# ViT block: attention on diagonal 32x32 array tiles, q and k turned by VectorE block transposes, output token-major, loop shorter by two stages

**Profiler page.** How to read it: one execution, slowest core, us unless ns; L and a number is a source line. 1 busy time by engine, 2 the same in 40 slices (tenths; PEclk the granted TensorE clock), 3 DMA queues, 4 the chain that set the end, 5 groups by cost and what they waited for, 6 DMA issues and landing times.

```text
span 162.1 us, 2692 instructions
## 1 busy us (share of the span) xinstructions
PE 136.3 (84%) x777; PEld 86.2 (53%) x782; DVE 120.4 (74%) x392; ACT 85.3 (53%) x179; POOL 83.0 (51%) x116
## 2 busy tenths in 40 slices
PE   0498999799999978998997999999999778987460
PEld 0347358688888934665454655555545534433330
DVE  2144379877888779965865789988989895898953
ACT  3105201747224362396537746759586964679530
POOL 7300018767677637970014535547486693456621
PEclk9999999999999999999999999999999995569655
DMA  4999369400000000000000000000000000000021
GB/s 115 225 343 307 115 90 287 102 0 0 0 2 4 0 0 0 0 2 0 0 4 2 0 0 4 0 0 4 0 2 0 6 0 0 0 26 24 24 73 49
DMA packets 6111, 7.34 MB, mean 45 GB/s; under 512 B 1745, under 2 KB 4593, under 8 KB 6098
## 3 DMA queue, kind: packets, MB, share of 16 engines
q1 hardware_dynamic: 5778, 6.69, 14.2%
q0 software_dynamic: 96, 0.20, 0.8%
q10 hardware_dynamic: 224, 0.30, 0.8%
HBM read 6.39 MB, written 0.79 MB: 44 GB/s over the span
## 4 chain that ended last, share of the span: by engine, by line
PE 46%; DVE 26%; issue 9%; ACT 8%; DMA 4%; POOL 3%; SPq 0%; POOLq 0%; DVEq 0%; ACTq 0%
PE ps L1167 12%; DMA tokw_a<-in_L_tok_W_dram 4%; PE ps L1186 3%; PE ps L1220 3%; POOL st L241 2%; DVE qk L634 2%; ACT xT L414 2%; PE ps L1262 2%; PE ps L1272 2%; PE ps L1219 2%; PE ps L1241 2%; DVE wabs L643 2%; DVE e_qk L632 2%; PE ps L1199 2%; DVE st L612 2%
## 5 line engine op out<-in xcount | busy, mean ns | idle before, releaser
L265 POOL TENSOR_TENSOR RO<-VO,neg_half 128x12 f32<-128x12 f32 x8 | 18.4, 2298 | 24.9 <-DVE VO L807 24.9
L1167 PE MATMUL ps<-xT,x_in 128*128 128x512 f32 x48 | 25.0, 612 | 1.9 <-ACT xT L414 1.9
L332 ACT COPY xT<-ps 128x512 f32<-128x512 f32 x9 | 9.3, 1100 | 18.6 <-PE ps L976 18.6
L752 DVE TENSOR_TENSOR xT<-ps,mask 128x512 f32<-128x512 f32 x24 | 16.4, 685 | 3.5 <-PE ps L1167 3.1
L1020 PE MATMUL ps<-tokwT,xT 128*128 128x192 f32 x96 | 17.1, 328 | 0.0
L414 ACT COPY xT<-ps 32x384 f32<-32x384 f32 x32 | 15.0, 468 | 3.6 <-PE ps L1129 2.8
L1020 PEld LDWEIGHTS ps<-tokwT,xT 128*128 128x128 f32 x96 | 15.4, 190 | 0.9 <-issue 0.9
L278 POOL TENSOR_TENSOR x_in<-x_in,gout_bc 128x512 f32<-128x512 f32 x8 | 10.2, 1269 | 9.6 <-ACT x_in L468 7.6
L241 POOL TENSOR_TENSOR st<-st,neg_half 128x1 f32<-128x1 f32 x8 | 4.3, 542 | 20.3 <-DVE st L614 20.3
L976 PE MATMUL ps<-ident,x_re 128*128 128x128 f32 x48 | 9.0, 349 | 6.7 <-DVE x_re L556 6.2
L353 ACT ACTIVATE e_qk<-ps,cst,h 128x384 f32<-128x384 f32 x8 | 5.3, 668 | 15.3 <-PE ps L1045 15.3
(11 more groups left out here) (201 smaller groups left out, 354.2 us busy)
## 6 DMA issues: line engine op xcount, KB each, us to landing
x_in<-in_x_dram SPq DMA_DIRECT2D x6, 512.0 KB, 7.1
win_s<-in_L_ffn_w_in_dram SPq DMA_DIRECT2D x1, 768.0 KB, 8.1
out_dram<-y SPq DMA_DIRECT2D x8, 96.0 KB, 1.6
tokw_a<-in_L_tok_W_dram SPq DMA_DIRECT2D x1, 384.0 KB, 6.8
wq_a<-in_L_attn_Wqkv_dram SPq DMA_DIRECT2D x1, 288.0 KB, 3.8
wout_a<-in_L_ffn_w_out_dram SPq DMA_DIRECT2D x1, 256.0 KB, 6.4
gout_bc<-in_L_ffn_g_out_dram SPq DMA_DIRECT2D x1, 256.0 KB, 5.0
tokw_b<-in_L_tok_W_dram ACTq DMA_DIRECT2D x1, 192.0 KB, 3.5
```

The lines of the kernel that those rows point to most:

```text
L265: g.tensor_tensor(RO[:, t % 2, :], VO[:, t % 2, :], neg_half[:], ALU.pow).then_inc(s["ro"], 1)
L332: a.copy(xT[:, g, k, :].rearrange("p (n w) -> p w n", w=GRID), ps[:, k % 2, :].rearrange("p (w n) -> p w n", w=GRID)).then_inc(s["xt_act"], 1)
L752: v.tensor_tensor(pT[:, t % 2, cc * 4 * P:(cc + 1) * 4 * P].rearrange("p (j n) -> p j n", j=4), ps[:, (0, 1, 0)[cc], :].rearrange("p (j n) ...
L1167: m.matmul(ps[:, bank, :], kT[:, t % 2, cc * P:(cc + 1) * P], qB[:, t % 2, cc * 4 * P:(cc + 1) * 4 * P], start=True, stop=True).then_inc(s ...
```

**Old kernel.**

| | value |
|---|---|
| median of 3 executions | 164.56 us |
| the three | 159.78, 164.76, 164.56 us |
| span of the profiled execution | 162.1 us |
| mean granted TensorE clock | 0.935 |
| busy share | PE 84%, DVE 74%, ACT 53%, POOL 51% |

**Reference program.**

```python
q_f = (jax.nn.elu(q) + 1.0).reshape(B, L, H, d)
k_f = (jax.nn.elu(k) + 1.0).reshape(B, L, H, d)
v_f = v.reshape(B, L, H, d)
kv_gated = jnp.einsum('blhd,blhe->blhde', k_f, v_f) * (1.0 + gate)[..., None, None]
kv_states = jnp.cumsum(kv_gated, axis=1)
z_states = jnp.cumsum(k_f, axis=1)
out_num = jnp.einsum('blhd,blhde->blhe', q_f, kv_states)
den = jnp.sum(q_f * z_states, axis=-1, keepdims=True) + 1e-06
out = _ln(out_num / den, mn_w, mn_b)
attn_out = out.reshape(B, L, D)
return (attn_out @ Wproj + bproj, gate)
```

**Change tried.**

- q and k features are written into a two-tile buffer with 48 columns for each head (16 used), zeroed once. `turn_qk` on VectorE transposes it in 32x32 blocks, q as six blocks with each head's rows and zeros, k as pairs of heads; this runs in the first loop, one iteration after `features`. TensorE's turns of q and k, ScalarE's `q_evac`, VectorE's `k_evac` and the zeroing of one tile of qk per iteration on GpSimd go.
- Scores are computed only within blocks of 32 tokens: 24 products of 32 rows x 64 columns a tile, where there were 3 of 128 rows x 512. They lie on the diagonal 32x32 tiles of the array. The mask is one 128x384 operation a tile where it was three of 128x512.
- `attend` has 48 products of 32 rows x 17 columns a tile where it had 12 of 128 x 128, and writes bank 7 with tokens on the partitions. `o_evac` and `turn_o` go. `attend` itself now waits for `an_done` of the tile before.
- The loop has 9 instead of 11 iterations beyond the tiles: attention of tile t lies in iteration t, everything behind it two iterations earlier than before. The order of the other steps on the engines is as it was.

```diff
-    DEPTH = 11
+    DEPTH = 9
-        qk = sb("qk", [P, TILES, 2 * H * HP])
+        qk = sb("qk", [P, 2, 2 * H * HS])
+        qT, kT = sb("qT", [P, TILES, H * HP]), sb("kT", [P, TILES, D])
...
             def o_square(t):
-                act.wait_ge(s["ot_mm"], t + 1)
+                act.wait_ge(s["pv_mm"], t + 1)
...
+            def turn_qk(t):
+
+                dve.wait_ge(s["qk_done"], t + 1)
+                q = qk[:, t % 2, 0:H * HS].rearrange("p (b w) -> p b w", b=NB)[:, :, 0:2 * HP]
+                k = qk[:, t % 2, H * HS:2 * H * HS].rearrange("p (b j w) -> p b j w", b=NB, j=2)[:, :, :, 0:DH]
+                v.transpose(qT[:, t, :].rearrange("p (b w) -> p b w", b=NB), q)
+                v.transpose(kT[:, t, :].rearrange("p (b j w) -> p b j w", b=NB, j=2), k).then_inc(s["qk_turned"], 1)
...
+            def mask_scores(t):
+
+                dve.wait_ge(s["s_mm"], t + 1)
+                if t == 0:
+                    need("mask32")
                 if t >= 2:
                     dve.wait_ge(s["pv_mm"], t - 1)
+                v.tensor_tensor(heads(pT[:, t % 2, :], H), heads(ps[:, 0, 0:H * HP], H),
+                                mask32[:].unsqueeze(1).to_broadcast([P, H, HP]), ALU.mult).then_inc(s["p_done"], 1)
...
+            def scores(t):
+
+                pe.wait_ge(s["qk_turned"], t + 1)
+                if t == 0:
+                    pe.wait_ge(s["silu"], 1)
                 if t >= 1:
+                    pe.wait_ge(s["p_done"], t)
+                for b in range(NB):
+                    for j in range(P // HP):
+                        r = slice(HP * j, HP * (j + 1))
+                        ins = m.matmul(ps[r, 0, b * 2 * HP:(b + 1) * 2 * HP], kT[r, t, b * HP:(b + 1) * HP],
+                                       qT[r, t, b * 2 * HP:(b + 1) * 2 * HP], start=True, stop=True)
+                ins.then_inc(s["s_mm"], 1)
...
             def attend(t):
+                pe.wait_ge(s["p_done"], t + 1)
                 if t % TPH == 0:
                     pe.wait_ge(s["gate_done"], t // TPH + 1)
 
                 if t >= 1:
-                    pe.wait_ge(s["oT_ev"], t)
...
+                    pe.wait_ge(s["an_done"], t)
...
                 for hd in range(H):
...
+                    for j in range(P // HP):
+                        r = slice(HP * j, HP * (j + 1))
+                        ins = m.matmul(ps[r, 7, hd * HP:hd * HP + DH + 1], pT[r, t % 2, hd * HP:(hd + 1) * HP],
+                                       vaug[r, t, hd * HP:hd * HP + DH + 1], start=True, stop=True)
                 ins.then_inc(s["pv_mm"], 1)
```

The new orders in the second loop, TensorE and ScalarE:

```diff
             for i in range(TILES + DEPTH):
...
+                if i < TILES:
+                    attend(i)
+                if i + 1 < TILES:
+                    scores(i + 1)
                 if 0 <= i - 3 < TILES:
+                    turn_xq(i - 3)
+                if 0 <= i - 1 < TILES:
+                    turn_an(i - 1)
+                if 0 <= i - 7 < TILES:
+                    ffn_out(i - 7)
+                if 0 <= i - 1 < TILES:
+                    project(i - 1)
...
                 if 0 <= i - 3 < TILES:
+                    quant_in(i - 3)
+                    xq_evac(i - 3)
                 if 0 <= i - 6 < TILES:
+                    quant_mid(i - 6)
+                if 0 <= i - 1 < TILES:
+                    an_evac(i - 1)
+                if i < TILES:
+                    o_square(i)
```

More of the change, by code:

```diff
@@ L37, in vit_block @@
     HP = 32
+    HS = 48
+    NB = H // 2
     HC = H // 4
@@ L81, in vit_block @@
         wp_a, wp_b = sb("wp_a", [P, D]), sb("wp_b", [DR, D])
-        mask = sb("mask", [P, P])
+        mask, mask32 = sb("mask", [P, P]), sb("mask32", [P, HP])
         wps_a, wps_b = sb("wps_a", [P, D]), sb("wps_b", [DR, D])
@@ L155, in vit_block @@
         s = {n: sem("s_" + n) for n in names}
-        for n in ("s_mm", "p_done"):
-            s[n] = [sem(f"s_{n}{cc}") for cc in range(HC)]
         def heads(ap, n):
@@ L303, in _ @@
             for i in range(TILES + DEPTH):
+                if 0 <= i - 2 < TILES:
+                    block_rstd(i - 2)
+                if 0 <= i - 9 < TILES:
+                    last_rstd(i - 9)
                 if 0 <= i - 4 < TILES:
[L305 to L313, removed]
+                    gain_mid(i - 4)
+                if i < TILES:
+                    head_rstd(i)
+                if 0 <= i - 4 < TILES:
+                    mid_rstd(i - 4)
         @block.scalar
@@ L425, in o_square @@
                              scale=EPS_LN ** 0.5).then_inc(s["sq_done"], 1)
[L427 to L431, removed]
             def an_evac(t):
@@ L477, in _ @@
             gate_tables(0)
-            q_evac(0)
             gate_params(0)
@@ L483, in _ @@
             gate_end(0)
-            q_evac(1)
             for i in range(TILES + DEPTH):
[L486 to L493, removed]
                 if 0 <= i - 3 < TILES:
-                    an_evac(i - 3)
-                if 0 <= i - 2 < TILES:
-                    o_square(i - 2)
+                    quant_in(i - 3)
+                    xq_evac(i - 3)
                 if 0 <= i - 6 < TILES:
[L499 to L507, removed]
+                    quant_mid(i - 6)
[3 more added lines that the diff above has]
+                    o_square(i)
+                if 0 <= i - 4 < TILES:
+                    mid_square(i - 4)
+                if 0 <= i - 3 < TILES:
+                    swish(i - 3)
+                if 0 <= i - 6 < TILES:
+                    z_evac(i - 6)
+                if i == 0:
                     gate_sin(1)
                     weight_evac(1)
-                if i == 3:
+                if i == 1:
                     gate_end(1)
@@ L632, in features @@
                 link(v.tensor_scalar(e, e, 1.0, None, ALU.min))
-                dve.wait_ge(s["qk_zero"], max(t, 1))
-                v.scalar_tensor_tensor(out=heads(qk[:, t, :], 2 * H)[:, :, 0:DH],
+                if t == 0:
+                    dve.wait_ge(s["qk_zero"], 1)
+                if t >= 2:
+                    dve.wait_ge(s["qk_turned"], t - 1)
+                v.scalar_tensor_tensor(out=heads(qk[:, t % 2, :], 2 * H)[:, :, 0:DH],
                                        in0=heads(ps[:, 6 + t % 2, 0:QK], 2 * H),
@@ L696, in _ @@
                     v.tensor_tensor(attnb_bc[:], ps[:, 0, 0:D], bproj_bc[:], ALU.add).then_inc(s["attnb"], 1)
+                if 0 <= i - 3:
+                    turn_qk(i - 3)
                 if 0 <= i - 2:
@@ L719, in _ @@
                     link(v.tensor_scalar(temp_bc[:], temp_bc[:], 0.5, None, ALU.mult))
+            turn_qk(TILES - 1)
             def gate_b(g):
@@ L736, in gate_c, with mask_blocks @@
                                 ALU.mult).then_inc(s["gate_done"], 1)
[L738 to L747, removed]
+            def mask_blocks():
+                dve.wait_ge(s["const"], 2)
+                for j in range(P // HP):
+                    r = slice(HP * j, HP * (j + 1))
+                    ins = v.tensor_copy(mask32[r, :], mask[r, HP * j:HP * (j + 1)])
+                tick(ins, "mask32")
+            def mask_scores(t):
+                dve.wait_ge(s["s_mm"], t + 1)
                 if t == 0:
-                    dve.wait_ge(s["const"], 2)
+                    need("mask32")
                 if t >= 2:
                     dve.wait_ge(s["pv_mm"], t - 1)
[L752 to L756, removed]
+                v.tensor_tensor(heads(pT[:, t % 2, :], H), heads(ps[:, 0, 0:H * HP], H),
+                                mask32[:].unsqueeze(1).to_broadcast([P, H, HP]), ALU.mult).then_inc(s["p_done"], 1)
+            mask_blocks()
             gate_a(0)
-            mask_scores(0, 0)
+            mask_scores(0)
             dve.wait_ge(s["wt_mm"], 1)
@@ L896, in _ @@
             for i in range(TILES + DEPTH):
[L897 to L906, removed]
-                if 0 <= i - 4 < TILES:
-                    max_in(i - 4)
@@ L937, in _ @@
[L937 to L946, removed]
-                if 0 <= i - 10 < TILES:
-                    last_var(i - 10)
-                if 0 <= i - 3 < TILES:
-                    gain_in(i - 3)
-                    attn_meansq(i - 3)
+                if 0 <= i - 8 < TILES:
+                    last_add(i - 8)
@@ new lines, in _ @@
+                if 0 <= i - 1 < TILES:
+                    head_norm(i - 1)
+                if 0 <= i - 4 < TILES:
+                    swiglu(i - 4)
+                if i + 1 < TILES:
+                    mask_scores(i + 1)
+                if 0 <= i - 2 < TILES:
+                    max_in(i - 2)
+                if 0 <= i - 5 < TILES:
+                    max_mid(i - 5)
+                if 0 <= i - 2 < TILES:
+                    scale_in_a(i - 2)
+                if i < TILES:
+                    head_var(i)
@@ new lines, in _ @@
+                if 0 <= i - 8 < TILES:
+                    last_bn(i - 8)
+                if 0 <= i - 2 < TILES:
+                    scale_in_b(i - 2)
```

(172 more changed lines are left out.)

53 lines of the change are left out of this document (5 added, 48 removed).

**After the run.** New time over old: 1.192, so slower.

The kernel now takes 191.7 us (median of 4 executions, 189.9 to 195.8) where before it took 162.3 us (median of 4, 159.8 to 164.8). The ratio is 1.192 with a 95% interval of 1.181 to 1.204. The profiled execution is the slowest of the four, 195.8 us with a span of 194.0 us; the other three had mean clocks of 0.678 to 0.693, so all four ran most of their time at the low clock.

A forecast was written before the change was run, and what follows sets the result against it. TensorE paced the second loop before; now a loop through bank 7 would bound it: seven intervals of 63.5 instead of 46.3 us, +17, with first loop net about zero and tail unchanged, giving 181 us, range 167 to 199.

The forecast's parts named there:

- The loop through the bank: Second loop: attend waits until head_norm frees bank 7; 9.4 us around, first interval 7, seven intervals 63.5 instead of 46.3 us.
- Price of the small products: Second loop: 144 weight-load and product pairs a tile at 33 ns each; attend 3.2 us, scores 1.6.
- pairs cost half, 16 ns, so the whole takes 160 us: Second loop: pairs on four diagonal tiles overlap, interval falls to 7 us, shorter start helps; chance of faster 0.12.
- The route of the loop: Second loop: from attend through scores, turns, an_evac, squares, sum and GpSimd power (2.34 us) to head_norm, 9.4 us.
- net about zero: First loop: VectorE transposes add 7 us, half on the path; removing q_evac's 2 us and two turns offsets that.
- gives nothing back: Behind the last attend: tail as long as before, 35 us; the two removed stages held only fill.
- would push it up towards 200: Whole kernel: dearer pairs or a lower granted clock, with so little in the array, would raise the time towards 200 us.

**Why the prediction was right in its number, and where its steps were off.**

**Forecast: slower, 181 us (167 to 199). Measured 191.7 us.** The side and the range held; the middle was 11 us low. That it was not further off is partly luck: two wrong terms of the loop made up for each other, and the clock, left out of the sum, cost some 15 us, by what idle products gave back.

**The main causes, as the runs show.** The change moved attend's output into a bank that stays taken until the head norm has read it, and made the next tile's attend wait for that. Giving odd tiles a second bank took 10.9 us back (184.0 to 173.1 us, both with idle full-array products in the first loop; the seven intervals from one attend to the next 64.1 to 52.5 us). The second cause is TensorE's clock, lost at 61 us and regained only for some 4 us near the end: idle products in the pauses of the first loop took about 7 us back (190.8, the median of the three shorter runs, to 184.0), two more ahead of each attend another 8 (173.1 to 165.3). With all three edits the kernel took 165.3 us, still 4.8 us more than the 160.5 us of before in the same job; that rest was not split further. It holds what the edits left or brought themselves: the clock was still low from 79.7 to 96.7 us, and the idle products kept TensorE busy for about 12 us of the second loop. VectorE's two transposes a tile may be part of it, too; alone they cost the kernel before about 4 us (1.029) when the clock was kept.

**The loop through the bank (step: "attend(t) writes it, head_norm(t) frees it").** Right for the first tiles, and the sum too: seven intervals forecast at 63.5 us (7, then 9.4 each), measured 66.3. But TensorE waited for head_norm ahead of four attends only (10.0 us in all). The intervals grew from 6.7 to 11.8 us, and in the last four TensorE at 1.2 GHz was busy 7.7 to 8.6 us; a second bank shortened the first three by 9.3 us and all later ones together by 2.3. Within the loop two terms were wrong and made up for each other:
- *Price of the small products, taken as 33 ns for a pair of weight load and product, as in the old attend.* Measured from start to start 13 ns for attend and 30 for scores at half clock, 9 and 17 at full clock. The forecast of 4.8 us a tile for both should have been 2.7 at half clock. Since 9 ns is possible, the old attend's 33 ns was no floor of issue, as the forecast took it; its products had 128 columns and all 128 rows. The rival "pairs cost half, 16 ns, so the whole takes 160 us" was near the price (19 ns on average at half clock, but 30 for the scores) and wrong about the outcome.
- *The route of the loop, taken through GpSimd's power.* In the interval of 9.1 us from attend(2) to attend(3) the power was ready at 110.24 us and head_norm began at 111.87: VectorE, in order, was still on the steps of the tile before, which wait for project, and on the gate's product (0.96 us). Project itself had become dear: it took 1.95 us (107.14 to 109.09) at half clock, where in the kernel before it took 1.01 us (102.90 to 103.91). What the small products cost less, VectorE's queue and the clock took back.

**The first loop (step: "net about zero").** This term failed most: attend(0) started 8.0 us later. The transposes' own 0.9 us a tile was priced rightly (0.57 + 0.34 us). What was missed is what they trigger: TensorE's wait near 59 us grew from 1.16 to 1.91 us and, right behind it, the granted clock fell from 2.4 to 1.2 GHz. With the transposes put alone into the kernel before, two of four runs took 179 us at a mean clock of 0.863, and the one with a trace lost the clock right there; the other two took 165 and 166 us. With idle products in those pauses, the new kernel's attend started at 79.9 us again, so "zero" would have been right with the clock kept.

**The tail (step: "gives nothing back").** It grew from 35.4 to 39.3 us, by the clock: with two banks and idle products in both loops it was 32.4 us, mostly at full clock, and without those in the second loop 39.4 us at half clock.

**The clock (step: named only as what "would push it up towards 200").** It was a side remark and happened in every execution (mean clock 0.665 to 0.693). It should have been in the sum: from 62 to 82 us TensorE was busy without a break in the kernel after, and a product of 128x512 there took up to twice as long (two took 1.92 us instead of 1.02). Why the clock did not come back is not shown: this kernel had both small products and pauses in place of wide products, and no run has one without the other. Pauses on the wait for head_norm are not needed for it, since with the second bank they were gone and the clock stayed at 0.50.

**What to carry to other kernels.**

When an engine is put between two uses of a buffer, count the whole loop, in-order neighbours included, and check for a second buffer before anything else: here it was worth 11 us of 30, nearly all of it on the first three tiles. Work moved to an engine off the path can still lengthen the busiest engine's pauses; read the granted clock by windows right behind each pause, and price the work behind it at both levels. A product count says little about time on small tiles. When wide products give way to many small ones, check the granted clock: here it stayed at 0.50 where it had been 1.00, and adding idle full-array work made the kernel faster. Such filler pays only while the clock is up; at the low clock it cost 2.4 us a tile.

**What the runs showed of the hardware that was not expected.**

- Small products on the diagonal 32x32 tiles go fast: at full clock 9 ns for a weight load and a product of 17 columns, 17 ns with 64 columns, start to start. The Trainium skill (TensorEngine Tiling (Array Packing), Instruction Overhead) gives about 60 cycles for each matmul; by that, an estimate from the page, attend's 96 would take 2.4 us at 2.4 GHz. The trace does not agree: 0.86 us.
- A busy TensorE alone did not bring the clock back. In the kernel after it was busy in 20 of 20 us from 62 to 82 us, mostly with full-array products, and the clock stayed at 0.50 to the end of that stretch; in the kernel before with the transposes added it came back after 27 us (63.5 to 90.5 us). With the second bank and no idle products in the second loop it was busy for 84% of 90 to 140 us, at 0.50; with two idle full-array products a tile it was 1.00 from 97 to 150 us but for some 3 us near 129. With one bank and the same idle products, the trace of a 187 us execution shows the clock rising and falling between the two levels. The Trainium skill (TensorE: Matmul & The Clock Gate, What's actually happening) says that the low clock is the default and that activity releases it. The runs of 174.1 and 165.3 us with idle products in both loops agree; the stretch from 62 to 82 us does not.
- TensorE stood still twice in the second loop of after where no wait on another engine shows, 1.3 us amid the products of one tile's scores (124.25 to 125.55) and 1.7 us amid those of the next (134.4 to 136.1). The packets of the larger instruction queue rose from 6 to 13 on the page's queue table, as the program grew from 2,692 to 4,210 instructions. That the one comes from the other was not tested.

```profile
125.55 0.63 PE L1098 MATMUL ps<-qT,kT 32*32 32x64 f32 x11 [1.30 <-issue]
...
136.12 1.48 PE L1098 MATMUL ps<-qT,kT 32*32 32x64 f32 x43 [1.70 <-issue]
```
